# A graph network with attention-routed experts: order of a sorting step, buffers and operand type of the slot coefficients, and the split of the weighed expert sums

## The edit

In the placing part VectorE's four pieces of a step are in another order: first the rows of the chunk two steps back (before: of the last chunk, at the end), last the compare of the next chunk's digits (before: first). The slot coefficients get two buffers at each stage (one-hot, its transpose, both PSUM tiles); `w_comp` is split once into three bf16 parts, and three bf16 matmuls take the place of a float32 one. Of the four experts' weighed sums three are made on TensorE (before: two), in six PSUM banks (two) with four buffers of diagonals (two).

```diff
             def placing(b, k, ii, fill=0, first=False, last=False):
-                if not last:
-                    hots(b + 1, 1 - k, ii + k)
+                if not fill:
+                    if not first:
+                        dve.wait_ge(permuted, b - 2)
+                    carry(b - 2, k)
                 yield
                 if fill != 1:
                     place_of(b - 1, 1 - k)
                 yield
                 tiles_of(b, k).then_inc(tiles_ready, 1)
                 yield
-                if fill != 1:
-                    if fill != 2:
-                        dve.wait_ge(permuted, b - 1)
-                    carry(b - 1, 1 - k)
+                if not last:
+                    hots(b + 1, 1 - k, ii + k)
                 yield
...
-        PE_EXPERTS, AHEAD_Y = 2, 12
+        PE_EXPERTS, AHEAD_Y, AHEAD_B, AHEAD_D = 3, 12, 6, 4
...
-        h_ps, y_ps, b_ps = ps[:, 0:2, :], ps[:, 2:4, 0:D], ps[:, 4:6, 0:D]
+        h_ps, y_ps, b_ps = ps[:, 0:2, :], ps[:, 2:4, 0:D], ps[:, 0:AHEAD_B, 0:D]
...
             turn_relations(0)
             for i in range(RS):
-                pe.wait_ge(relt_copied, i + 1)
-                if i:
-                    pe.wait_ge(coefs_made, i)
-                for q in range(RQ // QT):
-                    mm = nc.tensor.matmul(coef_ps[:, q * QT * BASES:(q + 1) * QT * BASES], relhot_t[:, q, :],
-                                          wcomp[:, :, :].rearrange("p q b -> p (q b)"), start=True, stop=True)
-                mm.then_inc(coef_ready, 1)
                 if i + 1 < RS:
                     turn_relations(i + 1)
+                pe.wait_ge(relt_copied, i + 1)
+                if i > 1:
+                    pe.wait_ge(coefs_made, i - 1)
+                for q in range(RQ // QT):
+                    for n in range(3):
+                        mm = nc.tensor.matmul(coef_ps[i % 2][:, q * QT * BASES:(q + 1) * QT * BASES], relhot_t[i % 2][:, q, :],
+                                              wparts[:, n, :], start=(n == 0), stop=(n == 2))
+                mm.then_inc(coef_ready, 1)
             for t in range(NT):
-                if t >= 2:
-                    pe.wait_ge(x_added, t - 1)
+                if t >= AHEAD_B:
+                    pe.wait_ge(x_added, t - AHEAD_B + 1)
...
+            dve.wait_ge(bg_in, 16 * (3 + QT))
+            left = wcomp[:, :, :].rearrange("p q b -> p (q b)")
+            for n in range(3):
+                link(V.tensor_copy(wparts[:, n, :], left))
+                if n < 2:
+                    link(V.tensor_tensor(wrest, left, wparts[:, n, :], ALU.subtract))
+                    left = wrest
             dve.wait_ge(placed_in, 16)
...
             relations(0)
+            relations(1)
             for i in range(RS):
-                if i + 1 < RS:
-                    dve.wait_ge(relt_ready, i + 1)
-                    relations(i + 1)
+                if i + 2 < RS:
+                    relations(i + 2)
                 dve.wait_ge(coef_ready, i + 1)
```

More of the change, by code:

```diff
@@ L993, in carry, with placing @@
                                     ALU.is_equal, ALU.mult).then_inc(carried_ready, 1)
-            def placing(b, k, ii, fill=0, last=False):
-                if not last:
-                    hots(b + 1, 1 - k, ii + k)
+            def placing(b, k, ii, fill=0, first=False, last=False):
+                if not fill:
+                    if not first:
+                        dve.wait_ge(permuted, b - 2)
+                    carry(b - 2, k)
                 yield
@@ L1048, in last_places, with last_carried @@
             def last_places():
+                dve.wait_ge(permuted, CHUNKS_S - 2)
+                carry(CHUNKS_S - 2, 0)
                 yield
                 yield place_of(CHUNKS_S - 1, 1)
+            def last_carried():
                 dve.wait_ge(permuted, CHUNKS_S - 1)
                 carry(CHUNKS_S - 1, 1)
-                yield
             for k in range(SETS):
@@ L1079, in _ @@
                 step(PLACED + b, parts=placing(b, b, 0, fill=b + 1))
-            with dve.Fori(1, CHUNKS_S // 2 - 1) as ii:
-                link.enter(ii - 1, 2 * PLACING)
+            for b in range(2, 4):
+                step(PLACED + b, parts=placing(b, b % 2, 1, first=(b == 2)))
+            with dve.Fori(2, CHUNKS_S // 2 - 1) as ii:
+                link.enter(ii - 2, 2 * PLACING)
                 for k in range(2):
                     step(ii * 2 + PLACED + k, parts=placing(ii * 2 + k, k, ii))
-                link.leave(CHUNKS_S // 2 - 2)
+                link.leave(CHUNKS_S // 2 - 3)
             for k in range(2):
@@ L1087, in _ @@
             step(AFTER, parts=last_places())
+            last_carried()
             segments_made = segments()
@@ L1185, in attention_and_experts @@
         free = W1[0][:, :, :].rearrange("p c f -> p (c f)")
-        relhot = free[:, 0:RELS * RQ // 2].bitcast(BF16).rearrange("p (g r q) -> p g r q", r=RELS, q=QT)
-        relation = free[:, RELS * RQ // 2:RELS * RQ // 2 + RELS * QT // 2].bitcast(BF16).rearrange("p (r q) -> p r q", r=RELS)
-        relhot_t = free[:, RELS * RQ:RELS * RQ + RQ // QT * P].rearrange("p (q e) -> p q e", e=P)
+        relation = free[:, 0:RELS * QT // 2].bitcast(BF16).rearrange("p (r q) -> p r q", r=RELS)
+        relhot = [free[:, RELS * QT // 2:][:, k * RELS * RQ // 2:(k + 1) * RELS * RQ // 2].bitcast(BF16)
+                  .rearrange("p (g r q) -> p g r q", r=RELS, q=QT) for k in range(2)]
+        free = W1[1][:, :, :].rearrange("p c f -> p (c f)")
+        relhot_t = [free.bitcast(BF16)[:, k * RQ // QT * P:(k + 1) * RQ // QT * P].rearrange("p (q e) -> p q e", e=P) for k in range(2)]
+        wparts = sb("wcomp_parts", [P, 3, QT * BASES], BF16)
         relb = sb("slot_relb", [P, KT], BF16)
@@ L1207, in attention_and_experts @@
         flags = sb("carry_flags", [P, 2, GW])
+        wrest = flags[:, :, :].rearrange("p n w -> p (n w)")[:, 0:QT * BASES]
         last_top = sb("last_top", [P, GW])
@@ L1226, in attention_and_experts @@
         R1 = R0 + 4 * NT * H
-        mean, off = sb("mean3", [P, NT]), sb("off3", [P, NT])
+        mean, off = rest[:, FC * 2 * HALF - 2 * NT:FC * 2 * HALF - NT], rest[:, FC * 2 * HALF - NT:FC * 2 * HALF]
         bg = sb("bg", [P, 3, C16])
         assert H == EXPERTS
-        PE_EXPERTS, AHEAD_Y = 2, 12
-        diag = [rest[:, R1 + k * PE_EXPERTS * P:R1 + (k + 1) * PE_EXPERTS * P].rearrange("p (e n) -> p e n", n=P) for k in range(2)]
+        PE_EXPERTS, AHEAD_Y, AHEAD_B, AHEAD_D = 3, 12, 6, 4
+        diag = [rest[:, R1 + k * PE_EXPERTS * P:R1 + (k + 1) * PE_EXPERTS * P].rearrange("p (e n) -> p e n", n=P) for k in range(AHEAD_D)]
         TOP = A + 2 * DC * NPAD
@@ L1239, in attention_and_experts @@
         agg_ps, xn_ps, upd_ps, tab_ps = ps[:, 0:2, 0:D], ps[:, 2:4, 0:D], ps[:, 4:6, 0:D], ps[:, 6:8, 0:CT * C16]
-        h_ps, y_ps, b_ps = ps[:, 0:2, :], ps[:, 2:4, 0:D], ps[:, 4:6, 0:D]
+        h_ps, y_ps, b_ps = ps[:, 0:2, :], ps[:, 2:4, 0:D], ps[:, 0:AHEAD_B, 0:D]
         lines_ps = ps[0:GW, 7, :].rearrange("p (n q) -> p n q", n=4)
         carry_ps = ps[:, 6, 0:EW]
-        relt_ps, coef_ps = ps[:, 0, :].bitcast(BF16)[:, 0:RQ // QT * P], ps[:, 1, 0:RQ * BASES]
+        relt_ps = [ps[:, k, :].bitcast(BF16)[:, 0:RQ // QT * P] for k in range(2)]
+        coef_ps = [ps[:, 2 + k, 0:RQ * BASES] for k in range(2)]
         cleared = sem("cleared2")
@@ L1404, in _ @@
                 act.wait_ge(relt_ready, i + 1)
-                nc.scalar.activation(relhot_t[:, :, :].rearrange("p q e -> p (q e)"), relt_ps, ACT.Copy).then_inc(relt_copied, 1)
+                if i > 1:
+                    act.wait_ge(coef_ready, i - 1)
+                nc.scalar.activation(relhot_t[i % 2].rearrange("p q e -> p (q e)"), relt_ps[i % 2], ACT.Copy).then_inc(relt_copied, 1)
             act.wait_ge(arg_ready, 1)
@@ L1420, in _ @@
                 for t in groups[g]:
-                    if t >= 2:
-                        act.wait_ge(b_ready, t - 1)
+                    if t >= AHEAD_D:
+                        act.wait_ge(b_ready, t - AHEAD_D + 1)
                     for e in range(PE_EXPERTS):
-                        nc.scalar.activation(diag[t % 2][:, e, :], ident[:, :], ACT.Copy, scale=gate[:, t, e:e + 1]).then_inc(diag_ready, 1)
+                        nc.scalar.activation(diag[t % AHEAD_D][:, e, :], ident[:, :], ACT.Copy, scale=gate[:, t, e:e + 1]).then_inc(diag_ready, 1)
                 if g:
@@ L1526, in _ @@
             nc.tensor.matmul(carry_ps[:, GW:EW], peak[:, 1:P + 1], ident[0:GW, C16:GW], start=True, stop=True).then_inc(carry_replies, 1)
-            pe.wait_ge(bg_in, 16 * (3 + QT))
             def turn_relations(i):
                 pe.wait_ge(relhot_ready, i + 1)
+                if i > 1:
+                    pe.wait_ge(relt_copied, i - 1)
                 for q in range(RQ // QT):
-                    mm = nc.tensor.transpose(relt_ps[:, q * P:(q + 1) * P],
```

(20 more changed lines are left out.)

## What the kernel has to compute

```python
x = x + gnn0(layernorm(x), src, dst)           # 3125 nodes x 256, 50000 edges: mean of neighbours' rows
x = x + ffn0(layernorm(x), edge_index)         # below
x = x + gnn1(layernorm(x), src, dst, rel, norm)
x = x + ffn1(layernorm(x))                     # 8 experts, 2 of them chosen

def ffn0(x, edge_index):                       # 32768 attention edges among the first 2048 nodes
    h = (x @ W_gat).reshape(M, 4, 4)           # heads x experts
    e = leaky_relu(a_src[src] + a_dst[dst]); alpha = segment_softmax(e, dst)
    scores = layernorm(segment_sum(h[src] * alpha, dst) + b_gat).mean(over heads)
    gate = softmax of the two largest scores, 0 for the others
    return sum(gate[e] * (gelu(x @ W1[e] + b1[e]) @ W2[e] + b2[e]) for e in range(4))

def gnn1(h, src, dst, rel, norm):              # 32 relations, 8 bases
    weight = einsum('rb,bio->rio', w_comp, bases)
    return relu(segment_sum((h[src] @ weight[rel]) * norm, dst))   # slot coefficient: w_comp[rel] * norm
```

## The kernel as it stood

| | |
|---|---|
| median of 3 runs | 2339.01 us (2338.85 to 2343.71) |
| the profiled execution | 2346.39 us, span 2344.6 us |
| busy share of the span: TensorE, VectorE, ScalarE, GpSimd | 75%, 56%, 29%, 45% |
| granted TensorE clock, mean | 0.829 |
| granted clock, TensorE and VectorE busy in 420 to 480 us (placing) | 0.75; 47.00 us and 38.67 us of 60 |
| the same in 1212 to 1320 us (coefficients) | 0.50; 80.88 us and 27.16 us of 108 |
| the same in 1320 to 1360 us (gates, first sums) | 0.70; 15.76 us and 34.27 us of 40 |

### Its profile

One profiled execution on the slowest core, in us unless ns is written; L12 is line 12 of the kernel. 1 busy time (PEld: TensorE's weight loads), 2 busy tenths in 40 slices (PEclk: granted clock), 3 DMA queues, 4 the chain that ended last, 5 costly groups with the idle time before them and its releaser, 6 DMA issues. The chain is left out here.

```text
span 2344.6 us, 36960 instructions
## 1 busy us (share of the span) xinstructions
PE 1755.0 (75%) x8828; PEld 1415.5 (60%) x8829; DVE 1318.3 (56%) x3771; ACT 673.0 (29%) x1497; POOL 1064.7 (45%) x1102
## 2 busy tenths in 40 slices
PE   0666677778775799999977445667776749995996
PEld 0344455555554678777766425666666648883875
DVE  5488866666676621133142577888888861117225
ACT  1010135455551232232211243333343320003221
POOL 0737766565630257777740007777777730000000
PEclk9887677777776679999975577898888879997998
DMA  3313333333322042332350044555555555421001
GB/s 134 106 48 96 103 109 101 102 101 103 108 56 71 1 51 69 89 91 69 97 156 1 28 145 116 153 158 157 159 158 158 158 151 193 144 108 41 1 1 55
DMA packets 166964, 231.35 MB, mean 99 GB/s; under 512 B 35716, under 2 KB 125478, under 8 KB 163558
## 3 DMA queue, kind: packets, MB, share of 16 engines
q0 software_dynamic: 47392, 105.58, 16.7%
q1 hardware_dynamic: 116176, 121.33, 16.6%
q10 hardware_dynamic: 3318, 3.50, 0.4%
HBM read 176.67 MB, written 106.07 MB: 121 GB/s over the span
## 5 line engine op out<-in xcount | busy, mean ns | idle before, releaser
L451 POOL DMA_INDIRECT shared_space<-xn_table,edge_source x391 | 384.9, 984 | 287.6 <-PE part L718 126.0
L451 POOL DMA_INDIRECT edge_rows<-xn_table,edge_source x391 | 381.3, 975 | 291.0 <-POOLq L1160 172.2
L1925 PE MATMUL part<-coef,held 128*128 128x128 f32 x2368 | 353.1, 315 | 173.6 <-ACT held L1915 116.5
L1925 PEld LDWEIGHTS part<-coef,held 128*128 128x128 f32 x2368 | 333.4, 227 | 193.4 <-DVE coef L1935 154.7
L718 PE MATMUL part<-shared_space,hot 128*128 x832 | 320.6, 526 | 112.0 <-DVE shared_space L1043 67.2
L1947 DVE SCALAR_TENSOR_TENSOR window_sums<-window_sums,fine_keep,part 128x256 f32 x592 | 284.3, 480 | 76.3 <-PE part L1925 65.1
L718 PEld LDWEIGHTS part<-shared_space,hot 128*128 128x128 f32 x832 | 195.0, 259 | 168.5 <-issue 141.1
L1915 ACT ACTIVATE held<-edge_rows 128x256 f32 x592 | 197.4, 404 | 315.7 <-POOLq L448 176.0
L1351 POOL DMA_INDIRECT gall<-attention_table,attention_source x256 | 245.3, 958 | 78.0 <-issue 77.7
L1043 DVE TENSOR_TENSOR shared_space<-shared_space,part 128x257 f32 x416 | 174.7, 420 | 69.7 <-PE part L718 25.0
L1935 DVE SCALAR_TENSOR_TENSOR coef<-iota,fine_target,slot_coefs 128x128 f32<-128x128 f32 x592 | 205.3, 348 | 0.0
(11 more groups left out here) (438 smaller groups left out, 2186.5 us busy)
## 6 DMA issues: line engine op xcount, KB each, us to landing
basis_sums<-window_sums SPq DMA_DIRECT2D x75, 1024.0 KB
z<-basis_sums SPq DMA_DIRECT2D x25, 1024.0 KB, 4.8
expert_rows<-ys SPq DMA_DIRECT2D x20, 640.0 KB, 3.5
shared_space<-expert_rows SPq DMA_DIRECT2D x25, 512.0 KB, 5.3
W<-in_L_ffn_W SPq DMA_DIRECT2D x20, 512.0 KB, 4.8
low_rows<-attention_digits SPq DMA_DIRECT2D x32, 256.0 KB, 3.6
xn_table<-shared_space SPq DMA_DIRECT2D x10, 640.0 KB, 3.6
shared_space<-xn_table,edge_source POOLq DMA_INDIRECT x391
```

The source lines that it names most:

```text
L451: pool.indirect_dma_start(rows[:, b % ring, 0:D], None, table, bass.IndirectOffsetOnAxis(ap=esrc[:, b:b + 1].bitcast(U32), axis=0)).then_i ...
L1925: mm = nc.tensor.matmul(part[:, n, c * P:(c + 1) * P], held[n][:, c * P:(c + 1) * P], coef[n][:, :, :].rearrange("p b w -> p (b w)"), star ...
```

## Expected

The prediction took nothing to overlap the three changed places, so each cut reaches the end: 2339 - 62 (placing loop) - 22 (coefficients) - 5 (weighed sums) = 2250 us, 8 in 10 between 2215 and 2284.

## On the chip

Faster: a run takes 5.5% less time than it did.

The changed kernel took 2210.01 us (median of 4 runs, 2209.16 to 2211.01) against 2338.93 us before, measured beside it (median of 4). The ratio is 0.9445, 95% interval 0.9428 to 0.9461: 129 us less. The profiled execution took 2209.66 us, its span is 2207.9 us.

A forecast was written before the change was run, and what follows sets the result against it.

The forecast's parts named there:

- the three places: Placing loop, coefficients and weighed sums: nothing before or after overlaps them, so cuts of 62, 22 and 5 us reach the end.
- the placing loop: Placing part: with the digit wait gone, a step falls from 12.90 to 10.9 us, gaining 2.0 x 31 = 62 us.
- the coefficient stage: Slot coefficients: two buffers end the ring, and a 3.03 us block gains 0.6 us, times 37 = 22 us.
- Twelve bf16 passes at the transposes' pace: Coefficient block: each pass costs what a transpose does (0.61 / 4), 1.83 us for twelve, so TensorE needs 2.44 us.
- the granted clock would stay at 0.50: Coefficient stage: the granted clock, 0.50 in the table by stretches before, was taken to stay there.
- The wait for the digits: Placing loop: VectorE's 3.12 to 3.40 us stand per step until digits land goes, but not all of it becomes time.
- The step was forecast at 10.9 us: Placing loop: one step takes 10.9 us, before 12.90, as TensorE is then nearly full, partly at the slow pace.
- The prediction's gain per step: Placing loop: 2.0 us gained in each of 31 steps, from 12.90 us to 10.9 us.
- The weighed sums: Weighed sums: VectorE loses 11 us over 25 tiles, but TensorE gets more matmuls and rows still come by transfer: 5 us gained.
- The way to be slower: Placing loop: closer packed TensorE stays at the slow pace, a step is about 16 us, kernel near 2410 us; slower chance 0.04.

## Looking back

### Why the prediction was wrong in size

Forecast were 2250 us (2215 to 2284) and 89 us gained; measured were 2210 us and 129 us. The direction was right, and so were the three places. The two large sizes were wrong, to opposite sides: about 60 us too little for the coefficients, about 20 us too much for the placing loop. That they partly cancel, so that the sum is off by 40 us only, is luck.

**The main cause: the coefficient stage gave 82 us, not 22.** Before, a block took 3.03 us in a ring of TensorE, ScalarE and VectorE; after, it takes 0.79 us, 37 times. The split into bf16 put alone into the kernel before gained 51.4 us, the two buffers alone 35.9 us. The first removes about 1.4 us of TensorE's work from every block, the second lets the rest overlap; only together do they reach 0.79 us. What holds the block at 0.79 us no run separates: by the trace TensorE is busy in 28.13 of the stage's 30.90 us, ScalarE waits 0.19 us for TensorE's transposes before a copy of 0.60 us, and VectorE has 0.71 us of work in a block.

**The step that failed** is "Twelve bf16 passes at the transposes' pace (0.61 / 4) are 1.83 us, so TensorE needs 2.44 us". The passes have 32 moving columns and the transposes 128; the prediction let a pass cost what a transpose costs, as if the columns did not matter. With the bf16 split alone, at the same granted clock of 0.50 as before, the twelve passes took 0.50 us and not 1.83 us, their weight loads 0.40 us (33 ns each in the mean), and the block fell to 1.62 us. In the changed kernel at 1.00 the loads took 0.37 us, 31 ns each. The pace of bf16 passes is thus neither the transposes' 0.15 us nor tied to the clock's level here. That three passes in a row shared a stationary matrix is not the reason either: with another one at every pass they still took 0.37 us, and the kernel 2208.65 us. Nor is it the transposing: four ordinary bf16 matmuls with 128 columns took 0.63 us at 0.50 and 0.39 us at 1.00, as four transposes do. So the number of moving columns is what remains, though no run changed it alone. The float32 passes are another matter: with two buffers and float32 TensorE was busy in all of 50 us and a block took 2.08 us. That is also less than the 0.61 + 1.91 = 2.52 us of the records: the prediction added up records that overlap, which is 0.44 us a block. In the Trainium skill, "TensorE: Matmul & The Clock Gate", the section "Weight-path perf modes — Fast Weight Load (FWL) and DoubleRow" says that loads of a full 128-column matrix are read faster when the type is not float32. The trace agrees, with 1.78 us for eight float32 load records before and 0.40 us for twelve bf16 ones at the same clock.

**That the granted clock would stay at 0.50** failed as well, but is worth little. The stage had 0.89 in the mean. At 0.50, in the first microseconds, two blocks' products began 0.90 us apart (1156.40 and 1157.30 us from the start); later 0.79 us. By this one interval the higher clock is worth about 0.1 us a block, an estimate of 4 us in all.

**The placing loop gave 42 us alone, not 62.** The wait for the digits went as foreseen: VectorE stood 97.0 us in 30 such waits before and in none after. The step was forecast at 10.9 us, since TensorE would be nearly full, and was 11.31 us in the mean (before: 12.66 us in the profiled execution, and 12.45 to 12.53 us in three others with the old order). What the prediction left out is the columns' single buffer: VectorE now has a chunk's places before TensorE has permuted the chunk before it, so ScalarE stood 55.8 us in 30 waits for the permutation, where it had waited for VectorE before. With a second buffer for the columns the step was 10.29 us and the kernel took 2176.50 us. So TensorE was not the limit at 10.9 us; it can do the step in 10.29 us, with a granted clock of 0.83 over the loop, where it was 0.80 without the second buffer and 0.77 before. The prediction's gain per step was also taken from one step of 12.90 us rather than the mean, which is another 0.24 us against the profiled execution and 0.4 us against the three others.

**The weighed sums gave 9 us by the traces and 12.0 us alone (interval about 4 us to each side), not 5.** The sum assumed that TensorE's third expert or the incoming rows would take back half of VectorE's 11 us. They took back little: a group of five tiles went from 10.93 us to 8.58 us.

**The way to be slower did not come**: the prediction saw the placing loop held at TensorE's lower clock once the engine is packed closer. Its granted clock rose instead, from 0.77 over the loop (312 to 704 us) to 0.80 (309 to 660 us), while its busy share rose from 79% to 86%.

The sum by the traces is 46.5 us up to the end of the stage with the placing loop, 81.7 us for the coefficients and 9.1 us for the weighed sums, 137.3 us in all. The profiled execution before was 7.5 us above its median, most of it in the first of these stages: in three other runs with the old order that stage was 5.6 to 8.5 us shorter. With their mean the first term is 39.7 us and the sum 130.5 us, beside the 129 us between the medians.

### What to carry to other kernels

Price a narrow matmul by its own type and width, and never by a neighbour with more columns. The float32 passes with 32 columns had weight loads in 1.78 of their 1.91 us; three bf16 passes for each, which give nearly the same sum where the other operand is a one-hot and so exact in bf16, took 0.50 us for the same block at the same granted clock, about a quarter. Take an engine's share of a block from where groups start and not from the sum of their records, which overlap. When a wait is cut out of a ring, go through every buffer of the ring for the one that is met next; here it was one column buffer, and it was worth 33.5 us more. Look for a stage in which three engines take turns at one buffer, as the coefficient blocks did: the time to win there is the whole block less the slowest engine's share.

### What the runs showed of the hardware that was not expected

TensorE can be busy in every microsecond of a stretch by the records and still have the lower clock: with two buffers and float32 passes of 32 columns it was busy 50.00 of 50 us and the granted clock was 0.50 (1.2 GHz). In the changed kernel the same stage, with bf16 passes and TensorE busy 28.13 of 30.90 us, rose from 0.50 to a mean of 0.89.

Twelve bf16 weight loads with 32-column matmuls took 0.40 us at the granted clock of 0.50 and 0.37 us at 1.00, 33 and 31 ns each in the mean: nearly the same at both levels. The four transposes beside them, with 128 columns, took 0.59 us at 0.50 (with the split alone) and 0.40 us at 1.00, and four ordinary bf16 matmuls with 128 columns 0.63 us and 0.39 us.
